# An adaptive-layernorm block with a Mamba-2 mixer and a mixture of experts: two lists of engine work in another order

## The chip, the cores and the metric

The kernel runs on one core of a Trainium2 chip. A core has TensorE (matrix products, PE), VectorE (DVE), ScalarE (ACT) and GpSimd (POOL), each with its own stream of instructions, and SyncE (SP), which here only issues DMAs. They run side by side and meet at semaphores. SBUF is the working memory of 128 partitions, PSUM the memory that TensorE writes. The metric is the time of the kernel on the device, in microseconds; less is better.

## The reference

`x` is 4 sequences of 2048 tokens with 512 features, all in 32-bit floats. Cut to what matters:

```python
mod = silu(c) @ w_mod                    # six rows of 512 for each sequence
h = layernorm(x) * (1 + ca) + sa
x = x + ga * mixer(h)
h = layernorm(x) * (1 + cb) + sb
x = x + gb * moe(h)                      # router, top 8 of 64 experts, a shared expert

def mixer(x):                            # the Mamba-2 block
    xn = x * rsqrt(mean(x * x) + eps) * norm_w
    z, xBC, dt = split(xn @ in_proj_w.T)
    xs, B, C = split(silu(conv4(xBC) + conv_b))
    dt = softplus(dt + dt_bias);  A = -exp(A_log)
    # by chunks of 128 tokens, for each of 16 heads of 64:
    y = (C @ B.T * exp(segsum(dt * A))) @ (dt * xs)        # inside the chunk
    y = y + C @ state * exp(cumsum(dt * A))                # from the chunks before
    state = state * exp(sum(dt * A)) + B.T @ (decay * dt * xs)
    y = (y + D * xs) * silu(z)
    return x + (y * rsqrt(mean(y * y) + eps) * gnorm_w) @ out_proj_w.T
```

## The kernel before

It has three parts, one after the other: the mixer with the router (function `mixer`), the experts over lists of tokens, and a last pass that adds everything up. Only `mixer` is touched.

`mixer` goes over 64 chunks of 128 tokens in a software pipeline. Step s handles chunk e = s + 2 (first layernorm, RMS norm), f = s + 1 (input projection, convolution, softplus of dt), c = s (the state-space part and the output projection, which gives `x1`), t = s - 1 (second layernorm and the router) and q = s - 2 (scatter of the token lists). There are 68 steps, s from -2 to 65, and in 61 of them (s = 1 to 61) every one of the five has a chunk. In each step a set of expert weights is also split into a high and a low part (L479 on ScalarE, L484 on VectorE, two pieces a step). The parity of the step is `p`.

Each engine has its own `step` function; the order of statements in it is the order in which that engine works through the step, and every statement waits for the semaphores named before it. Nothing reorders them. The streams that matter, in their order before:

- TensorE: four small products for c (L732 to L735), transposes of `xr` for f (L741), the rows of decays for c (`rows`, L754, two pairs of products: half j = 1 into bank 1, half j = 0 into bank 3), input projection of f in four groups (L777; transposes of `h2` for t ahead of group 3), dt (L781), router (L791), the product inside the chunk (L798), the one with the state (L810), new state (L819), z of f (L826), transposes of `y` (L833), ranks, transposes for the next chunk (L847), output projection (L854).
- ScalarE: 16 scaled copies of `tri` into `lm` (L635), copy of `xt` (L641), `xn_t` (L645), `eacs` and `btok` (L651, L653), exponentials of the rows (L657), `hn2` for t (L661), first taps of convolution groups 0 and 1 (L667), `hn` for e (L677), `h2_t` (L681), first taps of groups 2 and 3, later `sp_u`, the tanh of the convolution and so on.
- VectorE: small copies and `acs` (L899 to L910), `x1s` (L915), `lm` by C B (L922), statistics of e, first split piece (L484), the other taps (L948, 30 operations), `sp_x`, `sp_a` (L957, L959), the router's selection (L964 on), then `y` in five long operations (L1009 to L1022), `xbc` (L1025), the rest of softplus, `gz`, ranks, second split piece, `x1` (L1075, L1077) and its statistics.
- GpSimd: `xg` for f (L553, L556), `rs2` and `nm2` for t (L560, L562), `xt` times D, called `xd` below (L567), `h2` for t (L573, L575), `rs1` and `nm1` for e (L579, L581), `h` for e (L585, L587), `x2s` (L593), `tmp_s` (L599), `rr` (L604, L606), eight indirect DMAs of the token lists (L611), `r2` (L617, L620).

`nm2` is what ScalarE's `hn2` waits for, and `hn2` what GpSimd's `h2` waits for; `nm1`, `hn` and `h` hang together in the same way. `x1_done` is signalled by L1077 once a chunk, and `out_ps` by L854 before it: `x1` reads half 7, which lies in bank 3. L959 gives `sp_a` from `sp_x` and waits for nobody else.

Of the kernel before, what the change touches and what calls it, by code (L numbers as in the profile page):

```python
# [9 lines left out]
ALU = mybir.AluOpType  # L10
# [11 lines left out]
NH, HD = 16, 64  # L22
# [110 lines left out]
def mixer(nc, top, sem, tile, bank, half, env):  # L133
# [11 lines left out]
    with ExitStack() as ph:  # L145
# [10 lines left out]
        d_skip = sb("d_skip", [P, NH])  # L156
# [342 lines left out]
        with nc.Block() as block:  # L499
# [47 lines left out]
            def _(pool):  # L547
                def step(e, f, c, t, q, p, ws):
                    if f is not None:

                        at_least(pool, S["x1_done"], f - 1)
                        pool.wait_ge(S["h_done"], f + 1)
                        nc.gpsimd.tensor_tensor(xg[:, 1 - p, :], h[:], modrow(G_A, f), ALU.mult).then_inc(S["xg_half"], 1)  # L553
                        pool.wait_ge(S["xg_half"], f + 1)
                        pool.wait_ge(x_in[1 - p], 16 * (f // 2 + 1))
                        nc.gpsimd.tensor_tensor(xg[:, 1 - p, :], xg[:, 1 - p, :], xin[:, 1 - p, :], ALU.add).then_inc(S["xg_done"], 1)  # L556
                    if t is not None:
# [5 lines left out]

                    if c is not None:

                        pool.wait_ge(S["x1s_done"], c + 1)
                        nc.gpsimd.tensor_tensor(heads(xt[:]), heads(xt[:]), per_head(d_skip[:]),  # L567
                                                ALU.mult).then_inc(S["xd_done"], 1)
                    if t is not None:
                        pool.wait_ge(S["hn2_done"], t + 1)  # L570
                        at_least(pool, h2_st[1 - p], 16 * (t // 2))
                        at_least(pool, S["h2T_ps"], t - 1)
                        nc.gpsimd.tensor_tensor(h2[:, 1 - p, 0:DM], hn2[:], modrow(SC_B, t), ALU.mult).then_inc(S["h2_half"], 1)  # L573
                        pool.wait_ge(S["h2_half"], t + 1)
                        nc.gpsimd.tensor_tensor(h2[:, 1 - p, 0:DM], h2[:, 1 - p, 0:DM], modrow(SH_B, t), ALU.add).then_inc(S["h2_done"], 1)  # L575
                    if e is not None:
                        pool.wait_ge(S["ln1_var"], e + 1)
                        at_least(pool, S["hn_done"], e)
                        nc.gpsimd.tensor_tensor(rs1[:], ve1[:], minus_half[:], ALU.pow).then_inc(S["ln1_rs"], 1)  # L579
                        wait_apart(pool, S["ln1_rs"], e + 1, passed)  # L580
                        nc.gpsimd.tensor_scalar(nm1[:], mv1[:, 0:1], rs1[:], -1.0, ALU.mult, ALU.mult).then_inc(S["ln1_stat"], 1)  # L581

                        pool.wait_ge(S["hn_done"], e + 1)
                        at_least(pool, S["xr_done"], e)
                        nc.gpsimd.tensor_tensor(h[:], hn[:], modrow(SC_A, e), ALU.mult).then_inc(S["h_half"], 1)  # L585
                        pool.wait_ge(S["h_half"], e + 1)
                        nc.gpsimd.tensor_tensor(h[:], h[:], modrow(SH_A, e), ALU.add).then_inc(S["h_done"], 1)  # L587
                    if c is not None:

                        pool.wait_ge(S["x1s_done"], c + 1)  # L590
                        pool.wait_ge(S["exps"], c + 1)
                        at_least(pool, S["states_ps"], c)
                        nc.gpsimd.tensor_tensor(heads(x2s[:]), heads(x1s[:]), per_head(eacs[:, 2 * NH:3 * NH]),  # L593
                                                ALU.mult).then_inc(S["x2s_done"], 1)
                    if c is not None:

                        pool.wait_ge(S["etk_done"], c + 1)
                        at_least(pool, S["state_done"], c)
                        nc.gpsimd.tensor_tensor(heads(tmp_s[:]), heads(state[:]), per_head(etk[:]),  # L599
                                                ALU.mult).then_inc(S["tmps_done"], 1)  # L600
                    if e is not None:

                        wait_apart(pool, S["ssq_done"], e + 1, passed)
                        nc.gpsimd.tensor_scalar(rre[:], ssq[:], DM * LN_EPS, None, ALU.add).then_inc(S["rr_var"], 1)  # L604
                        pool.wait_ge(S["rr_var"], e + 1)
                        nc.gpsimd.tensor_tensor(rr[:], rre[:], minus_half[:], ALU.pow).then_inc(S["rr_done"], 1)  # L606
# [7 lines left out]
                    if c is not None:  # L614
# [4 lines left out]
                        at_least(pool, S["x1_done"], c)  # L619
                        nc.gpsimd.tensor_tensor(r2[:], r2e[:], minus_half[:], ALU.pow).then_inc(S["r2_done"], 1)  # L620

                steps(pool, step)
# [4 lines left out]
            def _(act):  # L627
                def step(e, f, c, t, q, p, ws):
                    if ws is not None:
                        split_hi(act, ws, 0)  # L630
                    if c is not None:
                        act.wait_ge(S["dt_done"], c + 1)
                        at_least(act, S["ydiag_ps"], c)
                        for hh in (*range(NH // 2, NH), *range(NH // 2)):
                            last = nc.scalar.activation(lm[:, hh * P:(hh + 1) * P], tri[:], ACT.Copy, scale=dta[:, hh:hh + 1])  # L635
                            if hh % 8 == 7:
                                last.then_inc(S["l_in"], 1)
# [16 lines left out]
                    if c is not None:  # L654
                        for j in (1, 0):
                            act.wait_ge(S["rows_ps"], 2 * c + 2 - j)
                            nc.scalar.activation(lm[:, j * DI:(j + 1) * DI], (bank[3] if j == 0 else bank[1])[:], ACT.Exp).then_inc(S["l_exp"], 1)  # L657
# [68 lines left out]
            def _(pe):  # L726
                def step(e, f, c, t, q, p, ws):
# [15 lines left out]
                    if c is not None:  # L743
                        for j in (1, 0):
                            if j == 1:
                                pe.wait_ge(S["xt_sb"], c + 1)
                            else:
                                at_least(pe, S["x1_done"], c)
                                at_least(pe, S["rank_done"], c - 1)
                            dst = bank[3] if j == 0 else bank[1]  # L750
                            pe.wait_ge(S["l_in"], 2 * c + 2 - j)
                            for i in range(2):
# [13 lines left out]
                    if f is not None:  # L766
                        pe.wait_ge(S["xnT_sb"], f + 1)
                        at_least(pe, S["gz_done"], 2 * f)
                        for g in range(XGROUPS):
                            if g == 2 and c is not None:  # L770
                                pe.wait_ge(S["l_exp"], 2 * c + 2)
                            if g == 3 and t is not None:
# [28 lines left out]
                    if c is not None:  # L801

                        if f is None:
                            pe.wait_ge(S["l_exp"], 2 * c + 2)
                        else:
# [54 lines left out]
            def _(dve):  # L860
# [34 lines left out]
                def step(e, f, c, t, q, p, ws):  # L895
# [23 lines left out]
                    if c is not None:  # L919
                        for j in (1, 0):  # L920
                            dve.wait_ge(S["l_exp"], 2 * c + 2 - j)
                            tt(heads(lm[:, j * DI:(j + 1) * DI], 8, P), heads(lm[:, j * DI:(j + 1) * DI], 8, P),  # L922
# [748 lines left out]
```

## Time and profile before

| what | us |
|---|---|
| median of 3 runs | 5882.49 |
| least, most | 5881.65, 5885.13 |
| the profiled execution | 5885.13 |
| its span in the profile | 5883.3 |
| one full step of `mixer` | 40.20 |
| first and last start of L754, the rows | 127.3, 2666.3 |

| engine | busy us | share of the span |
|---|---|---|
| TensorE, products | 5616.7 | 95% |
| TensorE, weight loads | 4289.9 | 73% |
| VectorE | 3600.0 | 61% |
| GpSimd | 3537.7 | 60% |
| ScalarE | 2627.2 | 45% |

The shares are means over parts with different limits, so they say little of `mixer` alone, which lasts to about 2700 us. There the steps repeat: from one to the next every instruction comes 40.2 us later. One step is therefore read in the timeline and taken for all. Times of the timeline are counted from the start of the span. The step read here starts with L732 at 1214.45 and its full length is seen from 1215.0 to 1255.2. The end of an instruction is its start and its duration; products of TensorE overlap, so a group's last product ends with the group.

### The profile page before, as it was taken

What the parts mean: (1) busy time and instruction counts of PE and PEld (TensorE: products, weight loads), DVE (VectorE), ACT (ScalarE), POOL (GpSimd) and SP (SyncE); (2) the same over time, 40 slices, a digit from 0 to 9 for tenths busy, and PEclk for the clock granted to TensorE, in tenths of its full rate; (3) what the DMA queues carried; (4) which work ended last, traced back from release to release, by engine and by line L of the source; (5) the groups of instructions that cost most, each with busy time, mean ns of one, the idle gap of its engine ahead of it and who ended that gap; (6) DMA issues with size and microseconds to landing.
All of it is one profiled execution on the core that took longest, in us unless ns stands there. A gap on an engine that the chain in (4) does not pass through costs nothing. (4 is left out here: it accounts for less than half of the span.)

```text
span 5883.3 us, 109800 instructions
## 1 busy us (share of the span) xinstructions
PE 5616.7 (95%) x28797; PEld 4289.9 (73%) x28798; DVE 3600.0 (61%) x10033; ACT 2627.2 (45%) x5588; POOL 3537.7 (60%) x2980
## 2 busy tenths in 40 slices
PE   4999999999999999994999999999999999999899
PEld 2666666666666666663888888887888888888687
DVE  3898898898898898883444444443444444444355
ACT  2555555555555555551333333333333333333322
POOL 2576676676676676673555555555555555555487
PEclk8999999999999999996999999999999999999999
DMA  5434444444444344343688788778778778877687
GB/s 195 149 144 163 146 156 159 145 153 157 154 155 154 144 159 150 143 160 129 140 224 221 182 202 222 172 169 239 147 173 202 160 159 223 209 195 181 128 275 254
DMA packets 340192, 1028.38 MB, mean 175 GB/s; under 512 B 57108, under 2 KB 61460, under 8 KB 339172
## 3 DMA queue, kind: packets, MB, share of 16 engines
q1 hardware_dynamic: 194232, 703.53, 32.7%
q0 software_dynamic: 145568, 321.56, 28.1%
q8 instruction: 118, 1.93, 0.1%
q14 instruction: 130, 1.06, 0.1%
q10 hardware_dynamic: 144, 0.29, 0.0%
HBM read 580.45 MB, written 444.74 MB: 174 GB/s over the span
## 5 line engine op out<-in xcount | busy, mean ns | idle before, releaser
L1333 POOL DMA_INDIRECT acc_dram<-y_e,ids x576 | 910.7, 1581 | 1110.1 <-ACT y_e L1406 689.8
L1214 PE MATMUL bank<-w_hi,x_hi 128*128 (+1 forms) x2560 | 1057.2, 413 | 0.0
L1214 PE MATMUL bank<-w_hi,x_lo 128*128 (+1 forms) x2560 | 1002.0, 391 | 0.0
L1214 PE MATMUL bank<-w_lo,x_hi 128*128 (+1 forms) x2560 | 1001.5, 391 | 0.0
L1424 DVE TENSOR_TENSOR h_lo<-bank,h_hi 128x256 fp32r<-128x256 f32 x576 | 243.7, 423 | 756.0 <-ACT h_hi L1395 755.7
L1406 ACT ACTIVATE y_e<-bank,xg_e 128x512 f32<-128x512 f32 x576 | 396.4, 688 | 692.9 <-PE bank L1214 692.9
L611 POOL DMA_INDIRECT list_dram<-tok_id,pos x512 | 595.7, 1163 | 155.9 <-issue 154.7
L1325 POOL DMA_INDIRECT xg_e<-h_dram,ids x576 | 571.1, 992 | 195.4 <-issue 175.3
L1400 ACT ACTIVATE th_f<-bank 128x256 f32<-128x256 f32 x576 | 221.3, 384 | 1014.8 <-PE bank L1214 1014.8
L777 PEld LDWEIGHTS bank<-xn_t,w_in 128*128 128x128 f32 x5120 | 587.5, 190 | 67.2 <-ACT btok L653 65.5
L777 PE MATMUL bank<-xn_t,w_in 128*128 128x131 f32 x5120 | 605.1, 276 | 14.9 <-ACT btok L653 14.2
L1433 DVE SCALAR_TENSOR_TENSOR hs_f<-th_f,bank 128x256 f32<-128x256 f32 x576 | 242.7, 421 | 607.8 <-ACT th_f L1400 607.8
L1214 PEld LDWEIGHTS bank<-w_hi,x_lo 128*128 128x128 f32 x2560 | 481.9, 188 | 104.2
L1214 PEld LDWEIGHTS bank<-w_lo,x_hi 128*128 128x128 f32 x2560 | 484.6, 189 | 79.8
L1214 PEld LDWEIGHTS bank<-w_hi,x_hi 128*128 128x128 f32 x2560 | 483.3, 189 | 81.1
L948 DVE SCALAR_TENSOR_TENSOR acc<-bank,conv_w,acc 128x128 f32<-128x128 f32 x1920 | 505.6, 342 | 8.2 <-ACT acc L667 8.1
L1214 PE MATMUL bank<-w_hi,h_hi 128*128 (+1 forms) x1280 | 499.0, 390 | 2.7 <-DVE h_lo L1424 1.6
L1214 PE MATMUL bank<-w_hi,h_lo 128*128 (+1 forms) x1280 | 500.0, 391 | 0.0
L1214 PE MATMUL bank<-w_lo,h_hi 128*128 (+1 forms) x1280 | 498.0, 389 | 0.0
L854 PE MATMUL bank<-w_out,y_t 128*128 128x512 f32 x1024 | 453.2, 596 | 1.2 <-ACT y_t L717 1.2
L826 PE MATMUL bank<-w_in,xn_t 128*128 128x512 f32 x1024 | 450.0, 592 | 0.8 <-DVE acc L948 0.8
L1429 DVE TENSOR_TENSOR x_lo<-bank,x_hi 128x512 fp32r<-128x512 f32 x576 | 392.2, 681 | 13.7 <-ACT x_hi L1390 13.7
(247 smaller groups left out, 10454.5 us busy)
## 6 DMA issues: line engine op xcount, KB each, us to landing
hi_dram<-w_hi_m SPq DMA_DIRECT2D x130, 768.0 KB, 3.3
lo_dram<-w_raw SPq DMA_DIRECT2D x130, 768.0 KB, 4.8
w_hi<-hi_dram SPq DMA_DIRECT2D x130, 768.0 KB, 7.6
w_lo<-lo_dram SPq DMA_DIRECT2D x130, 768.0 KB, 10.3
w_raw<-in_w_experts_dram SPq DMA_DIRECT2D x128, 768.0 KB, 5.0
acc_dram<-zeros SPq DMA_DIRECT2D x130, 256.0 KB, 2.8
acc_c<-acc_dram SPq DMA_DIRECT2D x128, 256.0 KB, 3.4
h_dram<-h SPq DMA_DIRECT2D x64, 288.0 KB, 3.9
```

Of the source, the lines that this page charges most:

```text
L611: pool.indirect_dma_start(list_dram, bass.IndirectOffsetOnAxis(ap=pos[:, p, k:k + 1], axis=0), tok_id[:, p:p + 1], None).then_inc(list_st[ ...
L777: last = nc.tensor.matmul(raw_of(i), w_in[:, k, m:m + P], xn_t[:, k, :], start=(k == 0), stop=(k == KD - 1))
L826: last = nc.tensor.matmul(half(j), xn_t[:, k, OLD:], w_in[:, k, j * 512:(j + 1) * 512], start=(k == 0), stop=(k == KD - 1))
L854: last = nc.tensor.matmul(half(7), y_t[:, i, :], w_out[:, i, :], start=(i == 0), stop=(i == KI - 1))
L948: last = stt(out=acc[:, i, :], in0=raw_of(i)[:, k:k + P], scalar=conv_w[:, i, k:k + 1], in1=acc[:, i, :], op0=ALU.mult, op1=ALU.add)
L1214: last = nc.tensor.matmul(acc, a, b, start=(i == 0), stop=(i == len(terms) - 1))
L1325: pool.indirect_dma_start(xg[:, r, :], None, h2_dram, bass.IndirectOffsetOnAxis(ap=ids[:, r:r + 1], axis=0)).then_inc(g_in[r], 16)
L1333: pool.indirect_dma_start(acc_dram[r % NACC], bass.IndirectOffsetOnAxis(ap=ids[:, r:r + 1], axis=0), y[:, r % YSLOTS, :], None, compute_op ...
L1406: nc.scalar.activation(y[:, r % YSLOTS, :], half(6 + r % 2), ACT.Copy, scale=xg_flat[:, bass.ds(e + (r * ROW + DM), 1)]).then_inc(S["y_sb" ...
L1424: nc.vector.tensor_tensor(h_lo[:, r, :], half(4 + r)[:, 0:KF * P], h_hi[:, r, :].bitcast(FP32), ALU.subtract).then_inc(S["hT_lo"], 1)
L1429: nc.vector.tensor_tensor(x_lo[:, r, :], half(r), x_hi[:, r, :].bitcast(FP32), ALU.subtract).then_inc(S["xT_lo"], 1)
L1433: nc.vector.scalar_tensor_tensor(out=hs[:, r, :], in0=th[:, r, :], scalar=1.0, in1=half(2 + r)[:, 0:FF], op0=ALU.add, op1=ALU.mult).then_i ...
```

## The change

Three lists are in another order; no arithmetic is added or left out.

On GpSimd `xg` is written at the end of a step for chunk e and no longer at the start of the next step for the same chunk (there called f). `h2` and then `x2s` come directly behind `nm2`; `xd` comes behind `tmp_s`, so the order is `nm2`, `h2`, `x2s`, `rs1`, `nm1`, `h`, `tmp_s`, `xd`, `rr`.

The two halves of the heads go in the order 0, 1 where they went 1, 0: in ScalarE's copies of `tri` and its exponentials, in TensorE's rows and in VectorE's product by C B. With it TensorE waits for `x1_done` (and `rank_done`) ahead of both pairs of rows, as half 0 writes bank 3. Ahead of group 2 of the input projection, and in steps without f ahead of L810, it waits for the first of the two exponentials of the chunk and no longer for both.

```diff
--- before.py
+++ after.py
@@ -546,14 +546,6 @@
             @block.gpsimd
             def _(pool):
                 def step(e, f, c, t, q, p, ws):
-                    if f is not None:
-
-                        at_least(pool, S["x1_done"], f - 1)
-                        pool.wait_ge(S["h_done"], f + 1)
-                        nc.gpsimd.tensor_tensor(xg[:, 1 - p, :], h[:], modrow(G_A, f), ALU.mult).then_inc(S["xg_half"], 1)
-                        pool.wait_ge(S["xg_half"], f + 1)
-                        pool.wait_ge(x_in[1 - p], 16 * (f // 2 + 1))
-                        nc.gpsimd.tensor_tensor(xg[:, 1 - p, :], xg[:, 1 - p, :], xin[:, 1 - p, :], ALU.add).then_inc(S["xg_done"], 1)
                     if t is not None:
                         pool.wait_ge(S["ln2_var"], t + 1)
                         at_least(pool, S["hn2_done"], t)
@@ -561,18 +553,19 @@
                         wait_apart(pool, S["ln2_rs"], t + 1, passed)
                         nc.gpsimd.tensor_scalar(nm2[:], mv2[:, 0:1], rs2[:], -1.0, ALU.mult, ALU.mult).then_inc(S["ln2_stat"], 1)
 
-                    if c is not None:
-
-                        pool.wait_ge(S["x1s_done"], c + 1)
-                        nc.gpsimd.tensor_tensor(heads(xt[:]), heads(xt[:]), per_head(d_skip[:]),
-                                                ALU.mult).then_inc(S["xd_done"], 1)
-                    if t is not None:
                         pool.wait_ge(S["hn2_done"], t + 1)
                         at_least(pool, h2_st[1 - p], 16 * (t // 2))
                         at_least(pool, S["h2T_ps"], t - 1)
                         nc.gpsimd.tensor_tensor(h2[:, 1 - p, 0:DM], hn2[:], modrow(SC_B, t), ALU.mult).then_inc(S["h2_half"], 1)
                         pool.wait_ge(S["h2_half"], t + 1)
                         nc.gpsimd.tensor_tensor(h2[:, 1 - p, 0:DM], h2[:, 1 - p, 0:DM], modrow(SH_B, t), ALU.add).then_inc(S["h2_done"], 1)
+                    if c is not None:
+
+                        pool.wait_ge(S["x1s_done"], c + 1)
+                        pool.wait_ge(S["exps"], c + 1)
+                        at_least(pool, S["states_ps"], c)
+                        nc.gpsimd.tensor_tensor(heads(x2s[:]), heads(x1s[:]), per_head(eacs[:, 2 * NH:3 * NH]),
+                                                ALU.mult).then_inc(S["x2s_done"], 1)
                     if e is not None:
                         pool.wait_ge(S["ln1_var"], e + 1)
                         at_least(pool, S["hn_done"], e)
@@ -587,17 +580,13 @@
                         nc.gpsimd.tensor_tensor(h[:], h[:], modrow(SH_A, e), ALU.add).then_inc(S["h_done"], 1)
                     if c is not None:
 
-                        pool.wait_ge(S["x1s_done"], c + 1)
-                        pool.wait_ge(S["exps"], c + 1)
-                        at_least(pool, S["states_ps"], c)
-                        nc.gpsimd.tensor_tensor(heads(x2s[:]), heads(x1s[:]), per_head(eacs[:, 2 * NH:3 * NH]),
-                                                ALU.mult).then_inc(S["x2s_done"], 1)
-                    if c is not None:
-
                         pool.wait_ge(S["etk_done"], c + 1)
                         at_least(pool, S["state_done"], c)
                         nc.gpsimd.tensor_tensor(heads(tmp_s[:]), heads(state[:]), per_head(etk[:]),
                                                 ALU.mult).then_inc(S["tmps_done"], 1)
+
+                        nc.gpsimd.tensor_tensor(heads(xt[:]), heads(xt[:]), per_head(d_skip[:]),
+                                                ALU.mult).then_inc(S["xd_done"], 1)
                     if e is not None:
 
                         wait_apart(pool, S["ssq_done"], e + 1, passed)
@@ -618,6 +607,14 @@
                         pool.wait_ge(S["r2_var"], c + 1)
                         at_least(pool, S["x1_done"], c)
                         nc.gpsimd.tensor_tensor(r2[:], r2e[:], minus_half[:], ALU.pow).then_inc(S["r2_done"], 1)
+                    if e is not None:
+
+                        at_least(pool, S["x1_done"], e - 1)
+                        pool.wait_ge(S["h_done"], e + 1)
+                        nc.gpsimd.tensor_tensor(xg[:, p, :], h[:], modrow(G_A, e), ALU.mult).then_inc(S["xg_half"], 1)
+                        pool.wait_ge(S["xg_half"], e + 1)
+                        pool.wait_ge(x_in[p], 16 * (e // 2 + 1))
+                        nc.gpsimd.tensor_tensor(xg[:, p, :], xg[:, p, :], xin[:, p, :], ALU.add).then_inc(S["xg_done"], 1)
 
                 steps(pool, step)
                 for p in range(2):
@@ -631,7 +628,7 @@
                     if c is not None:
                         act.wait_ge(S["dt_done"], c + 1)
                         at_least(act, S["ydiag_ps"], c)
-                        for hh in (*range(NH // 2, NH), *range(NH // 2)):
+                        for hh in range(NH):
                             last = nc.scalar.activation(lm[:, hh * P:(hh + 1) * P], tri[:], ACT.Copy, scale=dta[:, hh:hh + 1])
                             if hh % 8 == 7:
                                 last.then_inc(S["l_in"], 1)
@@ -652,8 +649,8 @@
                         at_least(act, S["states_ps"], c)
                         nc.scalar.activation(btok[:], half(4)[:, P:2 * P], ACT.Copy, scale=col(ends, c)).then_inc(S["btok_sb"], 1)
                     if c is not None:
-                        for j in (1, 0):
-                            act.wait_ge(S["rows_ps"], 2 * c + 2 - j)
+                        for j in range(2):
+                            act.wait_ge(S["rows_ps"], 2 * c + j + 1)
                             nc.scalar.activation(lm[:, j * DI:(j + 1) * DI], (bank[3] if j == 0 else bank[1])[:], ACT.Exp).then_inc(S["l_exp"], 1)
                     if t is not None:
                         act.wait_ge(S["ln2_stat"], t + 1)
@@ -741,14 +738,13 @@
                             last = nc.tensor.transpose(half(0)[:, k * P:(k + 1) * P], xr[:, k * P:(k + 1) * P], ident[:])
                         last.then_inc(S["xnT_ps"], 1)
                     if c is not None:
-                        for j in (1, 0):
+                        at_least(pe, S["x1_done"], c)
+                        at_least(pe, S["rank_done"], c - 1)
+                        for j in range(2):
                             if j == 1:
                                 pe.wait_ge(S["xt_sb"], c + 1)
-                            else:
-                                at_least(pe, S["x1_done"], c)
-                                at_least(pe, S["rank_done"], c - 1)
                             dst = bank[3] if j == 0 else bank[1]
-                            pe.wait_ge(S["l_in"], 2 * c + 2 - j)
+                            pe.wait_ge(S["l_in"], 2 * c + j + 1)
                             for i in range(2):
                                 at = j * DI + i * 512
                                 last = nc.tensor.matmul(dst[:, i * 512:(i + 1) * 512], above[:], lm[:, at:at + 512], start=True, stop=True)
@@ -768,7 +764,7 @@
                         at_least(pe, S["gz_done"], 2 * f)
                         for g in range(XGROUPS):
                             if g == 2 and c is not None:
-                                pe.wait_ge(S["l_exp"], 2 * c + 2)
+                                pe.wait_ge(S["l_exp"], 2 * c + 1)
                             if g == 3 and t is not None:
                                 transposes()
                             for i in group(g):
@@ -801,7 +797,7 @@
                     if c is not None:
 
                         if f is None:
-                            pe.wait_ge(S["l_exp"], 2 * c + 2)
+                            pe.wait_ge(S["l_exp"], 2 * c + 1)
                         else:
                             pe.wait_ge(S["taps"], XGROUPS * (f + 1))
                             pe.wait_ge(S["dt_raw"], f + 1)
@@ -917,8 +913,8 @@
                         at_least(dve, S["tmps_done"], c)
                         ts(etk[:], eacs[:, NH:2 * NH], col(ends, c), None, ALU.mult).then_inc(S["etk_done"], 1)
                     if c is not None:
-                        for j in (1, 0):
-                            dve.wait_ge(S["l_exp"], 2 * c + 2 - j)
+                        for j in range(2):
+                            dve.wait_ge(S["l_exp"], 2 * c + j + 1)
                             tt(heads(lm[:, j * DI:(j + 1) * DI], 8, P), heads(lm[:, j * DI:(j + 1) * DI], 8, P),
                                half(4)[:, 0:P].unsqueeze(1).to_broadcast([P, 8, P]), ALU.mult).then_inc(S["m_done"], 1)
                     if e is not None:
```

## Rows read from the trace of the kernel before

**Rows 1.** One step: length; busy us of PE, PEld, DVE, ACT, POOL; granted clock.

```profile
1215.00:1255.20 40.20, 39.09 (x211) 26.78 (x210) 35.82 (x107) 23.16 (x49) 28.16 (x25) 1.00 0.42 152
```

**Rows 2.** Waits of the whole run: engine line, waited for: us, times, longest.

```profile
POOL xg L553 <- DVE x L1077: 412.0, 62, 6.7
...
PE bank L833 <- DVE y L1022: 46.3, 61, 3.7
```

**Rows 3.** Line L959, all 64: ns least/median/most, first and last start.

```profile
L959 DVE SCALAR_TENSOR_TENSOR sp_a<-sp_x x64: 174/1478/1572, 113.5 to 2641.9; 128x16 f32<-128x16 f32 x64
```

**Rows 4.** Timeline 1215.4 to 1226.7: start us, us, engine line operation.

```profile
1215.44 0.69 DVE L1077 TENSOR_TENSOR x<-x,xg 128x512 f32<-128x512 f32 x1
...
1215.62 3.60 PE L754 MATMUL bank<-lm,above 128*128 128x512 f32 x8
...
1217.56 1.26 POOL L556 TENSOR_TENSOR xg<-xg,xin 128x512 f32<-128x512 f32 x1
...
1217.84 1.01 DVE L910 TENSOR_TENSOR acs<-acs 128x16 f32<-128x16 f32 x1
...
1218.78 1.21 DVE L915 TENSOR_TENSOR x1s<-xt,dt 128x1024 f32<-128x1024 f32 x1
...
1218.78 1.61 POOL L560 TENSOR_TENSOR rs<-ve,minus_half 128x1 f32<-128x1 f32 x1
...
1219.29 1.93 ACT L657 ACTIVATE lm<-bank 128x1024 f32<-128x1024 f32 x2
...
1219.44 8.37 PE L777 MATMUL bank<-xn_t,w_in 128*128 128x131 f32 x72 [0.22 <-ACT btok L653]
...
1220.61 0.27 POOL L562 TENSOR_SCALAR nm<-mv,rs 128x1 f32<-128x1 f32 x1 [0.21 <-POOL rs L560]
...
1220.83 1.91 POOL L567 TENSOR_TENSOR xt<-xt,d_skip 128x1024 f32<-128x1024 f32 x1
...
1221.09 0.82 ACT L661 ACTIVATE hn<-x,nm,rs 128x512 f32<-128x512 f32 x1
...
1222.69 1.27 POOL L573 TENSOR_TENSOR h<-hn,mod 128x512 f32<-128x512 f32 x1
...
1223.72 1.85 DVE L484 TENSOR_TENSOR w_raw<-w_raw,w_hi_m 128x1536 fp32r<-128x1536 f32 x1
...
1224.04 2.67 POOL L575 TENSOR_TENSOR h<-h,mod 128x512 f32<-128x512 f32 x1
```

**Rows 5.** Timeline of the same step, 1225.5 to 1236.3.

```profile
1225.50 7.90 DVE L948 SCALAR_TENSOR_TENSOR acc<-bank,conv_w,acc 128x128 f32<-128x128 f32 x30
...
1227.73 0.81 ACT L677 ACTIVATE hn<-xin,nm,rs 128x512 f32<-128x512 f32 x1 [1.43 <-POOL nm L581]
...
1228.45 0.56 ACT L681 COPY h_t<-bank 128x512 f32<-128x512 f32 x1
...
1228.62 1.27 POOL L585 TENSOR_TENSOR h<-hn,mod 128x512 f32<-128x512 f32 x1 [0.93 <-ACT hn L677]
...
1228.91 1.53 ACT L667 ACTIVATE acc<-bank,conv_b,conv_w 128x128 f32<-128x128 f32 x4
...
1229.79 1.08 PE L791 MATMUL bank<-w_router,h_t 128*128 128x64 f32 x8
...
1231.20 1.90 POOL L593 TENSOR_TENSOR x2s<-x1s,eacs 128x1024 f32<-128x1024 f32 x1
...
1233.06 1.90 POOL L599 TENSOR_TENSOR tmp_s<-state,etk 128x1024 f32<-128x1024 f32 x1
...
1233.52 1.48 DVE L959 SCALAR_TENSOR_TENSOR sp_a<-sp_x 128x16 f32<-128x16 f32 x1
...
1236.19 0.17 DVE L973 TENSOR_TENSOR gs<-g 128x8 f32<-128x8 f32 x1
```

**Rows 6.** Timeline of the same step, its end.

```profile
1237.78 7.03 PE L826 MATMUL bank<-w_in,xn_t 128*128 128x512 f32 x16
...
1244.17 1.22 DVE L1022 TENSOR_TENSOR y<-y,gz 128x1024 f32<-128x1024 f32 x1
```

## Prediction

> **What bounds the kernel now.** Read first the windows, for one step of the pipeline: step 1215.0 to 1255.2 is 40.20 us long and TensorE is busy 39.09 us of it at the full granted clock [rows 1]. The first part of the kernel is 61 such full steps (s = 1 to 61, where all five stages e, f, c, t and q have work), and only it is touched. A TensorE that is busy in 97% of a step looks like the bound, but not every us on another engine is then free. So read next the waits that TensorE has: 46.3 us in 61 places at L833, each time for `y` of VectorE [rows 2], which is the last operation of VectorE's chain. In the timeline, L826 ends at 1237.78 + 7.03 = 1244.81 and L1022, which gives `y`, at 1244.17 + 1.22 = 1245.39 [rows 6]. So each step is already ended by VectorE: whatever is late on its chain from the softplus and routing part (L959 on) to L1022 comes out of the step one to one, and a TensorE that is late by less than 0.58 us costs nothing.
>
> Read then what VectorE itself waits for, though no wait names it: instructions that are too long. L959 works on 128x16 and takes 174 ns at best, 1478 ns in the median [rows 3]. It starts at 1233.52 and ends at 1235.00, and GpSimd's L599 ends at 1234.96 [rows 5]. L910 (128x16 too, 1.01 us) ends at 1218.85, GpSimd's L556 at 1218.82 [rows 4]. It goes the other way too: L575 takes 2.67 us where L573, of the same shape, takes 1.27, and ends 1.14 us after VectorE's L484 has ended at 1225.57 [rows 4]. All of these read two tiles of SBUF. So a two-input operation of VectorE and one of GpSimd exclude each other, and the first comer holds the other up to its end. Who is next? At 1218.8 L556 ended with VectorE's L910 waiting; L910 and then L915 ran, and L560, whose turn on GpSimd had come at 1218.78, took 1.61 us, past L915's end at 1219.99 [rows 4]. The waiting VectorE goes first.
>
> **The change, part by part.**
>
> (1) `xg` is written at the end of step s for chunk e = s + 2 instead of at the start of step s + 1 for f = s + 2. Same buffer, same waits, same `x1_done`, the same neighbour before and after in GpSimd's stream: cost 0. GpSimd still waits there, 412.0 us in 62 places, 6.6 us each [rows 2]; that idle time also covers what the list's DMAs or `r2` come later by.
>
> (2) Rows of L754 in the order 0, 1. The first pair now waits for `x1_done`: L1077 ends at 1216.13, the pair began at 1215.62 [rows 4], so TensorE starts it about 0.6 us later, ends L754 at about 1219.85 instead of 1219.22, and starts L777 at 1219.85 instead of 1219.44: +0.4 on TensorE, as 0.22 of it was idle for `btok` before. The exponentials L657 start when `btok` is done, at 1219.29, and the second at 1220.25, after both pairs: no shift. The looser wait before group 2 (`l_exp`) removes nothing, since the exponentials end at 1221.22, long before. The +0.4 is hidden behind VectorE's chain; without that cover it would be 61 x 0.43 = 26 us.
>
> (3) GpSimd's order. Old: `nm2`, `xd` (L567), `h2` twice (L573, L575), `rs1`/`nm1` (L579), `h` twice, `x2s` (L593), `tmp_s` (L599), `rr`. New: `nm2`, `h2` twice, `x2s`, `rs1`/`nm1`, `h` twice, `tmp_s`, `xd`, `rr`. Nothing is added, but L567 had stood in the gap in which GpSimd would wait for `hn2` from ScalarE. I follow the step on the old clock.
>
> `nm2` is done at 1220.88 and `hn2` (L661) at 1221.91 [rows 4]. GpSimd now idles 1.1 us there and runs the first `h2` operation 1222.00 to 1223.27 and the second from 1223.35, where L573 had started at 1222.69. VectorE's L484 comes at about 1223.8 and had got in ahead of L575; now the second `h2` operation is 0.45 us ahead of it, and L484 waits: 1224.5 to 1226.23 instead of an end at 1225.57 (+0.66). `x2s`, next on GpSimd at 1224.6, then finds L484 running and ends as L575 had, 1.14 us (for 1.27 of work) after it, so 1.77 us for its 1.90: 1228.00. `hn` (L677) had begun 1.02 us after the end of L575 at 1226.71; it begins at 1229.02, 1.29 later than 1227.73, and ends at 1229.83.
>
> What is queued behind it on ScalarE: `h2_t` (L681) 1229.75 to 1230.31, and the first taps (L667) from 1230.22. TensorE's router products (L791) wait for `h2_t`: from 1230.4 instead of 1229.79, +0.6, which contains the +0.4 of part 2. VectorE's 30 conv operations (7.90 us, 0.263 each) start at 1226.16; the first 18 end at 1230.90, the last 12 need three first taps of 0.38 us each, done at 1231.38, so they end at about 1234.6 instead of 1233.4. L959 is ready at 1234.7.
>
> GpSimd meanwhile: `h` twice takes from 1229.92 as long as from 1228.62 to L593's start at 1231.20, so `tmp_s` runs 1232.50 to 1234.40 and `xd` 1234.36 to 1236.27 [rows 5]. L959 comes 0.3 us after `xd` has begun and is held until 1236.3; before, `tmp_s` held it to 1235.00. So VectorE's chain, and `y` at its end, is 1.3 us later: 1246.7. TensorE's products end at 1244.81 + 0.6 = 1245.4, before that (even if the taps put it 1.2 later it would be 1246.0), and it then waits 1.3 us for `y` at L833 where it waited 0.58. `rr` and the list's DMAs, behind `xd`, are 1.3 later too, as is everything else: the next step starts with the offsets of this one.
>
> **Sum.** +1.3 us x 61 = +79 us. Where did it come from: 1.1 us of the gap that `xd` no longer fills, and 0.2 more lost to L484 (1.63 where L575 lost 1.40). The profiled execution took 5885.1 us (span 5883.3) and is the slowest of the three shown, 2.6 over their median 5882.5; 5885.1 + 79 = 5964, against the median 5962. The steps at both ends of the stage, without one of the chunks, and all after it I put at 0.
>
> A rule can be set beside this. The Trainium skill's page "SBUF — State Buffer", section "Who interferes with whom", says that a VectorE instruction with two SBUF inputs contends with a GpSimd instruction that reads SBUF, and that the later to issue is blocked to the end of the other. The trace agrees where it shows it (L959's end beside L599's, 1235.00 and 1234.96); by the rule an `xd` put where `sp_a` comes due costs the 1.3 us above, and without it the step would stay as it is.
>
> **Unseen costs, from both sides.** The wait of L484 in front of `x2s` is not in the trace. If GpSimd keeps the port instead, `x2s` ends at 1226.5, L484 at about 1228.1, `rs1` is held behind it as L560 was behind L915, and `hn` starts at the same 1229.0: the conv ends at 1236.0, L959 is again let go by `xd` at 1236.3. Same sum. What can change it is how L959 and L484 fall.
>
> **Rivals.**
> B, `sp_a` slips in. If L959 is ready 0.3 us earlier, before `tmp_s` ends at 1234.40, it goes ahead of `xd`, with L964 and L966 behind it; `xd` then runs from about 1235.0 and holds the next two-input operation (L973, at 1236.19 before [rows 5]) to 1236.9. +0.75 a step, +46 us, 5928. For it: a margin of only 0.3; against it: two chains (taps and GpSimd) would have to be misjudged apart, as both hang on the same `hn`.
> C, L484 comes first. If `hn2` or L573 is 0.5 late, L484 beats the second `h2` operation as before, L575 ends at 1226.71 again and the whole 1.9 us of `x2s` stands in front of `rs1`: +1.9 a step, +114 us, 5997. Against: L661's start is set by `nm2`, which does not move.
> D, no difference. The long L959 has another cause than GpSimd's operation, so `xd` holds nothing. L959 would end at 1234.9, TensorE at 1245.4, `y` at 1245.3: a step as long as before, 5882 to 5890. The equal ends [rows 4, 5] speak against it.
> E, faster. If L484 does not hold `x2s` (the two overlap), GpSimd's chain is 1.63 earlier: `xd` ends at 1234.64, L959 at 1234.7 instead of 1235.0, and L833 starts about 0.2 earlier, TensorE's +0.4 allowed: -0.2 a step, -12 us, 5870. It decides from the point where `xd` ends before 1234.9. L575's 2.67 us speaks against it.
>
> **Numbers.** Forecast 0.60, B 0.14, C 0.12, D 0.07, E 0.04, and 0.03 for a dearer one (TensorE waits for late taps as well). What a measurement here can tell from no change is 0.2%, 12 us. Slower 0.89, same 0.07, faster 0.04. The likeliest gives 5962; B and C set the range, 5925 to 6000.
>
> **What would show it.** Right: steps of 41.5 us; TensorE's wait for `y` at L833 up from 0.76 (46.3 / 61) to some 1.4 us; L959 about 1.6 us long and ending with `xd`; `x2s` some 3.4 us long behind L484; ScalarE's `hn` waiting some 2.7 us for `nm1`; L754 starting after L1077. Wrong: L959 at 174 ns, or its end at that of `tmp_s` (B); L484 still at 1.85 us beside a long `h2` operation (C); `x2s` at 1.9 us beside L484 (E). My prediction fails above all if the phase of L959 against `xd` is off by a few tenths of a us.

## The result, and the profile after

The changed kernel takes 5990.98 us (median of 4 runs, 5987.83 to 5991.96), the kernel before 5883.81 us on the same chip. The ratio is 1.0179 (95% interval 1.0166 to 1.0192): 107 us slower, where 79 were forecast and rival C stood at 5997 us. The loss has two parts, and both can be read in the profile. The first is the one that was forecast.

This is the timeline of the changed kernel (its profiled execution took 5989.59 us), one step, with the rows that answer to [rows 4, 5, 6]. The lines of the kernel have moved: `x2s` is L567, `rs1`/`nm1` L572/L574, `tmp_s` L585, `xd` L588, router L787, taps L944, `sp_a` L955, `y` L1018, transposes of `y` L829.

```profile
1214.49 0.69 DVE L1073 TENSOR_TENSOR x<-x,xg 128x512 f32<-128x512 f32 x1
...
1215.24 3.70 PE L750 MATMUL bank<-lm,above 128*128 128x512 f32 x8 [0.41 <-DVE x L1073]
...
1218.78 8.27 PE L773 MATMUL bank<-xn_t,w_in 128*128 128x131 f32 x72
...
1222.40 1.27 POOL L561 TENSOR_TENSOR h<-h,mod 128x512 f32<-128x512 f32 x1
...
1222.77 2.52 DVE L484 TENSOR_TENSOR w_raw<-w_raw,w_hi_m 128x1536 fp32r<-128x1536 f32 x1
1223.63 3.42 POOL L567 TENSOR_TENSOR x2s<-x1s,eacs 128x1024 f32<-128x1024 f32 x1
...
1228.06 0.81 ACT L674 ACTIVATE hn<-xin,nm,rs 128x512 f32<-128x512 f32 x1 [2.53 <-POOL nm L574]
...
1229.40 1.10 PE L787 MATMUL bank<-w_router,h_t 128*128 128x64 f32 x8 [0.22 <-ACT h_t L678]
...
1230.44 3.19 DVE L944 SCALAR_TENSOR_TENSOR acc<-bank,conv_w,acc 128x128 f32<-128x128 f32 x12 [0.49 <-ACT acc L664]
...
1231.53 1.90 POOL L585 TENSOR_TENSOR tmp_s<-state,etk 128x1024 f32<-128x1024 f32 x1
...
1233.39 1.90 POOL L588 TENSOR_TENSOR xt<-xt,d_skip 128x1024 f32<-128x1024 f32 x1
...
1233.74 1.58 DVE L955 SCALAR_TENSOR_TENSOR sp_a<-sp_x 128x16 f32<-128x16 f32 x1
```

Read it against the old step with its origin at `x1` (1214.49 here, 1215.44 in [rows 4], so 0.95 to add). `hn` starts at 1229.01 on the old clock, where 1229.02 was worked out, and `sp_a` ends with `xd`, at 1236.3. L484 stretches from 1.85 to 2.52 us behind the second `h2` operation, and `x2s` from 1.90 to 3.42 behind L484. The step's end repeats from step to step:

```profile
1203.03 1.22 DVE L1018 TENSOR_TENSOR y<-y,gz 128x1024 f32<-128x1024 f32 x1
...
1204.30 1.09 PE L829 MATMUL bank<-ident,y 128*128 128x128 f32 x8 [1.35 <-DVE y L1018]
...
1244.50 1.22 DVE L1018 TENSOR_TENSOR y<-y,gz 128x1024 f32<-128x1024 f32 x1
...
1287.69 1.22 DVE L1018 TENSOR_TENSOR y<-y,gz 128x1024 f32<-128x1024 f32 x1
```

From 1203.03 to 1244.50 is 41.47 us, the length of most steps: 1.27 more than before, and 61 x 1.27 = 77 us. The next step takes 43.19. Of the 61 steps 17 are long in this way, most by some 1.7 us: 29 us. That is the second part, and it was not forecast. The windows of the changed kernel show what these steps have (length; busy us of PE, PEld, DVE, ACT, POOL; granted clock, DMA share, GB/s):

```profile
1215.30:1229.20 13.90, 13.88 (x100) 11.87 (x100) 13.31 (x31) 7.06 (x14) 11.27 (x10) 1.00 0.59 215
1229.20:1231.80 2.60, 2.40 (x22) 2.40 (x22) 2.11 (x9) 1.86 (x7) 2.52 (x3) 1.00 0.56 147
1231.80:1238.60 6.80, 6.80 (x25) 5.25 (x25) 6.38 (x35) 3.77 (x6) 6.15 (x6) 0.50 0.39 142
1238.60:1244.50 5.90, 5.90 (x15) 2.63 (x14) 5.69 (x14) 0.27 (x2) 4.46 (x5) 1.00 0.02 2
```

TensorE is busy without a break to 1229.2, waits 0.22 us for `h2_t` at L787, works on, and at 1231.8 its clock falls from 2.4 to 1.2 GHz for 6.8 us, with TensorE busy throughout; then it is back. The trace has 16 such stretches between 150 and 2600 us (one of them 10.2 us long) and a 17th at 2662 us. The 16 stand at the same place of their steps, 27.2 to 27.8 us after `y` ends, mostly three steps apart. The kernel before has none between 150 and 2600 us. What a fall costs is read from three steps in a row, and from L794 with the fall in it and without:

```profile
1204.25:1245.72 41.47, 40.54 (x205) 28.86 (x206) 36.61 (x107) 22.40 (x47) 28.30 (x26) 0.92 0.40 147
1245.72:1288.91 43.19, 41.13 (x214) 27.57 (x212) 36.61 (x107) 23.60 (x49) 29.71 (x26) 1.00 0.40 142
1288.91:1330.37 41.46, 39.25 (x209) 26.95 (x209) 36.61 (x107) 22.99 (x48) 28.29 (x26) 1.00 0.40 147
```

```profile
1230.34 5.69 PE L794 MATMUL bank<-x1s,lm 128*128 128x64 f32 x32
...
1247.58 1.04 PE L829 MATMUL bank<-ident,y 128*128 128x128 f32 x8
...
1273.52 3.74 PE L794 MATMUL bank<-x1s,lm 128*128 128x64 f32 x32
```

The first two steps hold 3.2 us more of TensorE's work than two steps like the third. Some 1.4 us of it is taken from waits, above all the 1.35 us at L829, which is not there at 1247.58. The rest, 1.7 us, is what the second step is longer by.

### The profile page after: what moved, and what is told of

It reads as the page before. It is cut to its first block and busy times, and to the rows that moved or that the text cites. A ratio compares the mean times of both kernels' runs of the same rounds, so it can differ in the third digit from the quotient of the medians.

```text
span 5987.8 us, 109800 instructions
## 1 busy us (share of the span) xinstructions
PE 5681.2 (95%) x28797; PEld 4343.3 (73%) x28798; DVE 3651.0 (61%) x10033; ACT 2616.0 (44%) x5588; POOL 3569.1 (60%) x2980
## 5 line engine op out<-in xcount | busy, mean ns | idle before, releaser
L944 DVE SCALAR_TENSOR_TENSOR acc<-bank,conv_w,acc 128x128 f32<-128x128 f32 x1920 | 507.1, 339 | 38.2 <-ACT acc L664 38.2
```

The source lines that it names most:

```text
L944: last = stt(out=acc[:, i, :], in0=raw_of(i)[:, k:k + P], scalar=conv_w[:, i, k:k + 1], in1=acc[:, i, :], op0=ALU.mult, op1=ALU.add)
```

## The experiments

A step is the distance from one end of `y` to the next; "undisturbed" is its usual length where no fall of the clock lengthens it. All ratios are to the kernel before on the same chip.

**Which part of the change.** e1 is the changed kernel with only this undone (cut to one engine's line; the same is undone in the other engines, with the waits that belong to it):

```diff
-                        for j in range(2):
+                        for j in (1, 0):
```

> The changed kernel with the halves of the heads back in the order 1, 0; GpSimd's order as changed. Theory (all of the loss is in GpSimd's order: xd stands where sp_a comes due): undisturbed steps of 41.5 us as in the changed kernel, about 5990 us or a little less, ratio 1.016 to 1.018. Rival (the wait of the rows for x1_done is part of the loss): steps of about 41.1 us and some 5965 us.

Measured: 5994.91 us, ratio 1.0189 (1.0172 to 1.0206), undisturbed steps 41.46 us, 18 stretches at half clock. The whole loss is there with GpSimd's order alone. e2 is the reverse, the order of the halves alone on the kernel before.

> The kernel before with the halves of the heads in the order 0, 1 and the wait for x1_done ahead of both; GpSimd's order as before. Theory: TensorE starts the rows 0.6 us and the input projection 0.4 us later, and the wait for y at L833 takes it up: steps of 40.20 us, the idle time before L833 down from 0.63 to about 0.2 us, 5884 us, ratio 1.000. Rival: the 0.43 us come out of the step, 40.6 us and 5910 us, ratio 1.0045.

Measured: 5881.99 us, 0.9997 (0.9988 to 1.0007), steps 40.20. The wait for `x1_done` is there, and the one for `y` (L832 here) has shrunk by what TensorE lost. The first of these rows is of the kernel before, the others of e2:

```profile
1245.44 1.09 PE L833 MATMUL bank<-ident,y 128*128 128x128 f32 x8 [0.63 <-DVE y L1022]
...
1202.67 1.09 PE L832 MATMUL bank<-ident,y 128*128 128x128 f32 x8 [0.46 <-DVE y L1021]
...
1213.60 3.70 PE L753 MATMUL bank<-lm,above 128*128 128x512 f32 x8 [0.40 <-DVE x L1076]
```

From 0.63 to 0.46: the new order puts TensorE 0.17 us back, not 0.43. e10 moves the two `xg` operations alone.

> The kernel before with the two xg operations alone moved from the start of a step to the end of the one before. Theory: GpSimd's stream is the same, 5884 us, steps of 40.20 us. Rival: at the end of a step the wait for x1_done holds up something behind it, slower by some tenths of a per cent.

Measured: 5883.55 us, 1.0000 (0.9990 to 1.0009), steps 40.19.

**Which operation of GpSimd.** e3 moves `xd` alone behind `tmp_s` on the kernel before (the diff is cut to the operation):

```diff
-                        nc.gpsimd.tensor_tensor(heads(xt[:]), heads(xt[:]), per_head(d_skip[:]),
-                                                ALU.mult).then_inc(S["xd_done"], 1)
...
                         nc.gpsimd.tensor_tensor(heads(tmp_s[:]), heads(state[:]), per_head(etk[:]),
                                                 ALU.mult).then_inc(S["tmps_done"], 1)
+                        nc.gpsimd.tensor_tensor(heads(xt[:]), heads(xt[:]), per_head(d_skip[:]),
+                                                ALU.mult).then_inc(S["xd_done"], 1)
```

> The kernel before with xd alone moved behind tmp_s; x2s stays behind h. Theory by the port: hn starts 0.6 us earlier, the conv is not held up by late first taps and ends at 1234.1 on the clock of the step before, sp_a is ready at 1234.2, before tmp_s ends at 1234.4, and so runs ahead of xd; xd then holds a later operation of the router's selection: +0.75 us a step, about 5930 us, ratio 1.008, and L959 short (some 0.3 us). Rival (xd takes the port as soon as tmp_s ends): L959 ends with xd, +1.25 us a step, about 5960 us. Rival (xd costs nothing here): 5884 us.

Measured: 5986.98 us, 1.0178 (1.0161 to 1.0195), undisturbed steps 41.40. The timeline shows the theory's order and the rival's price:

```profile
1233.67 1.90 POOL L594 TENSOR_TENSOR tmp_s<-state,etk 128x1024 f32<-128x1024 f32 x1
...
1235.28 0.32 DVE L959 SCALAR_TENSOR_TENSOR sp_a<-sp_x 128x16 f32<-128x16 f32 x1
...
1235.52 0.18 DVE L964 TENSOR_SCALAR sc<-trt 128x64 f32<-128x64 f32 x1
1235.53 1.94 POOL L599 TENSOR_TENSOR xt<-xt,d_skip 128x1024 f32<-128x1024 f32 x1
...
1235.74 1.81 DVE L966 TENSOR_TENSOR swb<-sc,b_router 128x64 f32<-128x64 f32 x1
```

`sp_a` was waiting when `tmp_s` ended and went ahead, 0.32 us. But the next two-input operation, L966, has to wait for its own input L964, GpSimd starts `xd` in between, and L966 (226 ns in the kernel before) takes 1.81 us. So slipping in saves next to nothing: +1.20 a step against +1.27. The 0.75 that rival B of the prediction gave this case was too little, since I let L966 through as well. There are 18 stretches at half clock, of 3.4 us, here beginning 1.5 to 1.9 us after `y` ends, close behind the wait at L833, which is 1.85 us long. Each lengthens its step by some 1.7 us, some 30 us in all, and so this run too lies over its rival's 5960.

e4 moves `x2s` alone ahead of `rs1`.

> The kernel before with x2s alone moved ahead of rs1; xd stays in the gap before h2. Theory: L484 meets the second h2 operation as before, hn starts 1.86 us later, h2_t and the first taps with it; TensorE reaches the router's products 1.15 us later and becomes the bound; sp_a comes at 1235.3 with GpSimd just done with tmp_s and takes 0.17 us: +0.55 us a step, about 5918 us, ratio 1.0055. Rival (the place of x2s carries the loss and not xd): +1.3 us a step, 5960 us or more.

Measured: 5966.83 us, 1.0143 (1.0126 to 1.0160). The undisturbed step is 40.65, +0.45 for the +0.55 worked out, and `sp_a` takes 0.18 us with GpSimd just done. But the time is 49 us over the forecast. Windows of this kernel, and two rows of its timeline:

```profile
1133.15 1.36 PE L791 MATMUL bank<-w_router,h_t 128*128 128x64 f32 x8 [0.97 <-ACT h_t L681]
1134.31 7.04 PE L798 MATMUL bank<-x1s,lm 128*128 128x64 f32 x32
```

```profile
1128.00:1133.80 5.80, 4.83 (x45) 4.73 (x43) 4.54 (x18) 2.52 (x7) 4.66 (x5) 1.00 0.67 271
1133.80:1144.00 10.20, 10.20 (x41) 8.65 (x40) 7.42 (x47) 5.01 (x10) 8.55 (x10) 0.50 0.35 105
```

`h2_t` is late by more here and TensorE's wait for it is 0.97 us. The clock falls 0.7 us after it, for 10.2 us, 11 times; each costs two steps (43.2 and 42.8 us instead of 40.65), 4.7 us together, or 52 us. The step without the clock was priced within 0.1 us; the clock was left out. The effects of the two moves do not add up: `xd` alone gives 1.20, `x2s` alone 0.45, both 1.27.

**Is it `xd` that holds `sp_a`?** e9 halves `xd` in the changed kernel. It leaves out the factor D for 8 of the 16 heads, so its values are not those of the reference and only its time is of use:

```diff
-                        nc.gpsimd.tensor_tensor(heads(xt[:]), heads(xt[:]), per_head(d_skip[:]),
-                                                ALU.mult).then_inc(S["xd_done"], 1)
+                        nc.gpsimd.tensor_tensor(heads(xt[:, 0:DI // 2], NH // 2), heads(xt[:, 0:DI // 2], NH // 2),
+                                                per_head(d_skip[:, 0:NH // 2]), ALU.mult).then_inc(S["xd_done"], 1)
```

> The changed kernel with xd (xt times D) done for the first 8 of the 16 heads only, so that this GpSimd operation is about 0.97 us long and not 1.90; the skip term of the other 8 heads is left without its factor D. Theory (sp_a waits for the end of xd): sp_a, y and the step come 0.93 us earlier, undisturbed steps of 40.55 us and not 41.47, L959's fellow (L955) 0.65 us long and not 1.58, the wait for y at L829 0.4 us. The stretches at half clock, which follow the wait at L787 that is unchanged, stay; with them some 5920 to 5970 us. Rival (it is the place of h2 and x2s that costs, not xd): steps stay at 41.47 us and the run at 5991 us.

Measured: 5923.66 us, 1.0065 (1.0048 to 1.0082), undisturbed steps 40.61.

```profile
1168.32 1.04 POOL L588 TENSOR_TENSOR xt<-xt,d_skip 128x512 f32<-128x512 f32 x1
1168.67 0.72 DVE L955 SCALAR_TENSOR_TENSOR sp_a<-sp_x 128x16 f32<-128x16 f32 x1
```

`xd` is 0.86 us shorter, `sp_a` 0.86, and the step 0.86. `h2` and `x2s` stand where they did, so their place alone does not make the 1.27. The wait of 0.22 us at L787 is in every step as before, and was followed by 7 falls of the clock only.

**What the falls of the clock hang on.** Two kernels add work to TensorE in the changed kernel, with the same values.

```diff
-                        for j in range(2):
+                        for j in (0, 1, 0):
                             last = nc.tensor.matmul(bank[2][:, j * 512:(j + 1) * 512], btok[:],
```

> The changed kernel with work added: TensorE does the first of its two products for the new state (L815) a second time in every step, 0.86 us more of TensorE that give the same values. It stands before z, so it shortens the 1.35 us that TensorE waits for y at L829. Theory (the lost 28 us beyond 61 x 1.27 come from stretches at half clock, and these from TensorE's waits): steps stay at 41.47 us, fewer or no stretches at half clock, as little as 5884 + 78 = 5962 us, faster than the changed kernel's 5991 with more work in it. Rival (the clock falls whatever TensorE does): as many stretches, 5991 us. Rival (TensorE's work counts in full): 5991 + 61 x 0.86 = 6043 us.

Measured: 6048.14 us, 1.0279 (1.0262 to 1.0296). The number is near that of the rival in which the work counts in full, but the steps say otherwise: undisturbed ones are 41.48, the wait at L829 has fallen to 0.49, and there are 28 stretches at half clock instead of 16. (The trace is of an execution of 6036.37 us, the fastest of the four.) A fall now costs 2.57 us, a step of 44.05, and not 1.7: the filler has used up 0.86 us of the wait that would have taken it up. The filler left the 0.22 us wait at L787 alone.

```diff
-                        for k in range(KD):
+                        for k in 3 * tuple(range(KD)):
                             last = nc.tensor.transpose(half(5)[:, k * P:(k + 1) * P], h2[:, 1 - p, k * P:(k + 1) * P], ident[:])
```

> The changed kernel with the four transposes of h2 done three times in every step, some 0.9 us more of TensorE with the same values. They stand just before the 0.22 us wait for h2_t at L787, which is gone with them, and shift the rest, so the wait at L829 falls from 1.35 to some 0.7 us. Theory as for the state product: 41.47 us a step, few or no stretches at half clock, 5962 us. If only the short wait at L787, 2.5 us before each fall, matters, the stretches vanish here and stay with the state product; if only the wait at L829 matters, the other way round. Rival: 5991 us or more.

Measured: 5965.55 us, 1.0137 (1.0120 to 1.0154), 25 us faster than the changed kernel with more work in it; steps of 41.47 and no stretch at half clock. Its timeline has:

```profile
1218.70 1.08 PE L787 MATMUL bank<-w_router,h_t 128*128 128x64 f32 x8
...
1234.57 1.09 PE L829 MATMUL bank<-ident,y 128*128 128x128 f32 x8 [0.86 <-DVE y L1018]
```

The wait at L787 is gone, the one at L829 is still 0.86. It takes within 4 us of 5884 + 61 x 1.27 = 5962: this is the loss without the clock. The same filler in e4:

> The kernel before with x2s moved ahead of rs1 (measured 1.0143, undisturbed steps 40.65 us, 11 stretches at half clock of 10 us) and with the transposes of h2 done three times, 0.9 us of added TensorE work that fits in the 0.97 us wait for h2_t at L791. Theory: without that wait no stretches at half clock; steps of 40.65 us, about 5912 us, ratio 1.005, some 55 us faster with more work. Rival: the stretches stay, 5967 us or more.

Measured: 5930.86 us, 1.0076 (1.0059 to 1.0093); 36 us faster than e4, steps of 40.65, and 4 falls left in place of 11. One step of it:

```profile
1180.03:1220.68 40.65, 40.08 (x218) 27.73 (x217) 34.63 (x107) 23.00 (x48) 28.61 (x26) 1.00 0.42 150
```

TensorE is idle 0.57 us in it, of which 0.25 and 0.22 are the waits at L847 and L777 that the kernel before has too. So some 0.1 us of the 0.97 at L791 is left. A timeline does not mark waits under 0.15 us. This run therefore does not show whether the clock falls without that wait.

**A version that beats both.** e7 moves `tmp_s` of the kernel before between `nm1` and `h` (the diff shows the new place; the same lines are gone behind `x2s`):

```diff
                         nc.gpsimd.tensor_scalar(nm1[:], mv1[:, 0:1], rs1[:], -1.0, ALU.mult, ALU.mult).then_inc(S["ln1_stat"], 1)
+                    if c is not None:
+                        pool.wait_ge(S["etk_done"], c + 1)
+                        at_least(pool, S["state_done"], c)
+                        nc.gpsimd.tensor_tensor(heads(tmp_s[:]), heads(state[:]), per_head(etk[:]),
+                                                ALU.mult).then_inc(S["tmps_done"], 1)
+                    if e is not None:
                         pool.wait_ge(S["hn_done"], e + 1)
```

> The kernel before with one move of its own: tmp_s (L599) goes between nm1 and h, into the 0.93 us in which GpSimd waits for hn. Theory: GpSimd's long operations end at 1234.0 instead of 1234.96 on the clock of the step before, sp_a and with it y come 0.95 us earlier, TensorE no longer waits for y (0.63 us) and is the bound: -0.55 us a step, 39.65 us, about 5850 us, ratio 0.994. Rival (y is not what ends the step): 5884 us. Rival (h one us later puts a wait elsewhere, at the RMS norm): slower.

Measured: 5830.71 us, 0.9908 (0.9892 to 0.9925), steps of 39.30.

```profile
1203.00 1.90 POOL L587 TENSOR_TENSOR tmp_s<-state,etk 128x1024 f32<-128x1024 f32 x1
1203.08 0.81 ACT L678 ACTIVATE hn<-xin,nm,rs 128x512 f32<-128x512 f32 x1 [1.43 <-POOL nm L581]
...
1204.87 1.27 POOL L592 TENSOR_TENSOR h<-hn,mod 128x512 f32<-128x512 f32 x1
...
1208.87 0.51 DVE L960 SCALAR_TENSOR_TENSOR sp_a<-sp_x 128x16 f32<-128x16 f32 x1
...
1220.00 1.04 PE L834 MATMUL bank<-ident,y 128*128 128x128 f32 x8
...
1221.23 1.09 PE L848 MATMUL bank<-ident,xbc 128*128 128x128 f32 x8
```

```profile
1180.47:1219.77 39.30, 38.95 (x210) 26.88 (x209) 34.85 (x107) 23.15 (x48) 28.12 (x26) 1.00 0.43 156
```

`sp_a` is 0.51 us long where it was 1.48, and TensorE no longer waits for `y` (0.63 before). It is now idle 0.35 us of a step where it was idle 1.11 [rows 1]: beside the wait for `y`, some 0.1 of the 0.25 us that its products of `xbc` waited (L847 before, L848 here) is gone. And it is busy 0.14 us less (38.95 for 39.09), the cause of which stays open. Together that is the -0.90 measured; the forecast of -0.55 counted the wait for `y` alone.

## Why the prediction was right, and where it was short

- That VectorE's chain to `y`, and not TensorE, ends the step: right. e2 puts TensorE back and costs nothing. e9 shortens `sp_a` by 0.86 and the step follows by 0.86. e7 shortens it by 0.97 and the step by 0.90, with no wait for `y` left.
- `xg` for nothing: right (e10). The halves for nothing: right (e2), though TensorE loses 0.17 us by them and not 0.43.
- That two-input operations of VectorE and GpSimd exclude each other, and that the waiting VectorE goes first: right. L484 is 2.52 us long, `x2s` 3.42 (forecast 3.4), `sp_a` 1.58 (1.6), its end that of `xd`. The page "SBUF — State Buffer" of the Trainium skill, section "Who interferes with whom", says of the first of the two that a VectorE instruction with two SBUF inputs contends with a GpSimd instruction that reads SBUF. e9 agrees with it: 0.86 us off `xd` is 0.86 off `sp_a`.
- `hn` 1.29 us later, the wait at L829 of 1.3 us, steps of 41.5: measured 1.28, 1.35 and 41.47. (The 0.76 us that the prediction has TensorE wait for `y` before is a mean with some longer waits in it; the usual one is 0.63.) ScalarE waits 2.53 us for `nm1`, forecast 2.7. The split of the 1.3 was a little off: `x2s` loses 1.52 us to L484 (3.42 for 1.90), which is 0.12 more than L575's 1.40 and not 0.2. Also, `q` = s - 2 has no chunk at s = 1, so 60 steps have all five chunks and not 61. The extra time is none the less in 61 distances between the ends of `y`.
- Short was the sum: +79 us forecast, +107 measured. Its term 1.3 x 61 is right (77, and 79 in e6). Missing is the granted clock, which the sum held at 1.00 for every step as in [rows 1]: 17 steps of 1.7 us more, 29 us. The prediction had TensorE wait for `h2_t` (0.6 later, hidden) and did not ask what becomes of TensorE's clock. e6, where that wait is filled and the clock does not fall, takes 5966 us.
- Rival C's 5997 us is near the measured time by chance: its mechanism did not occur, as L484 came second. That 5991 lies inside the range of 5925 to 6000 is luck too, as C set the upper end and nothing in the range stood for the clock. Rival B's order occurred in e3, at +1.20 a step and not +0.75.

What stays open is what decides whether the clock falls. Every kernel here with falls between 150 and 2600 us has a wait of TensorE shortly ahead of them that is new or longer than in the kernel before (in e8 it is the rest of 0.1 us). But e2 has a new one of 0.40 us at L753 and no fall; with the same 0.22 us at L787 there were 7, 16 and 28 falls in e9, the changed kernel and e5. So the length of the wait alone does not decide. Its place in the step, or something of the rest of the step, matters too, and these runs do not separate the two.

## What to carry to other kernels

In a list of work written by hand, an operation that stands in a gap of its engine can be free there and dear elsewhere (`xd`, 1.90 us long, cost 1.27 a step); before moving one, look for the gap it fills. Look for instructions far over their usual duration on VectorE and GpSimd: a 128x16 operation of 1.5 us is a wait that no view of waits shows, and moving its partner into a gap (e7) gave 0.9%. When TensorE is near its bound, a new wait of some tenths of a us can cost twice, once as idle time and once by the granted clock: of the kernels with one, e2 had no falls, and the changed kernel lost 29 us by them. Look at the granted clock of more than one step.

## What the runs showed of the hardware that was not expected

TensorE's clock fell to 1.2 GHz for 6.8 us at a time in a stream that was busy 39.25 of 41.46 us (3.4 us at a time in e3, 10.2 in e4). A filler of 12 short transposes in place of 4, with no wait left at L787, took all falls away: 5991 to 5966 us. A filler of similar size elsewhere (one product, 0.86 us) left that wait in place: 28 falls in place of 16, and 6048 us.
